# Masked attention with residual norm: pairs of projection and value items ahead of the attention matmuls

**Trace summary.** One profiled execution on the slowest core, in us unless ns is written; L12 is line 12 of the kernel. 1 busy time (PEld: TensorE's weight loads), 2 busy tenths in 40 slices (PEclk: granted clock), 3 DMA queues, 4 the chain that ended last, 5 costly groups with the idle time before them and its releaser, 6 DMA issues.

```text
span 968.0 us, 13315 instructions
## 1 busy us (share of the span) xinstructions
PE 884.2 (91%) x4504; PEld 452.1 (47%) x4504; DVE 778.2 (80%) x1840; ACT 573.1 (59%) x906; POOL 668.1 (69%) x237
## 2 busy tenths in 40 slices
PE   6899999989999899998999989998999989999874
PEld 2444454444545454454544545444444445445433
DVE  4889877888788887888787887878877887788596
ACT  4556757456774576646676475754767457662651
POOL 0057596947979299774979749695697938979514
PEclk9999999999999999999999999999999999999998
DMA  4300021000320013000140001400023000200021
GB/s 157 99 22 23 12 88 44 23 12 12 106 81 13 20 44 120 23 23 11 45 130 12 22 12 44 131 23 12 12 69 106 23 22 1 88 1 1 1 87 44
DMA packets 39825, 43.97 MB, mean 45 GB/s; under 512 B 1744, under 2 KB 35664, under 8 KB 39760
## 3 DMA queue, kind: packets, MB, share of 16 engines
q1 hardware_dynamic: 39760, 43.13, 13.9%
HBM read 34.73 MB, written 8.39 MB: 45 GB/s over the span
## 4 chain that ended last, share of the span: by engine, by line
PE 71%; DVE 18%; ACT 5%; issue 4%; DMA 1%; DVEq 0%; SPq 0%; ACTq 0%
PE ot_ps L315 22%; PE ps L299 12%; PE ps L335 11%; PE ps L325 7%; DVE ps L460 6%; PE ps L363 6%; PE ps L343 6%; PE ps L303 4%; DVE ps L439 4%; PE ps L353 3%; DVE staged L483 2%; ACT probs L618 2%; ACT staged L639 2%; DVE y L491 2%; DVE stats L495 1%
## 5 line engine op out<-in xcount | busy, mean ns | idle before, releaser
L793 POOL TENSOR_TENSOR psums<-psums,probs 128x2048 f32<-128x2048 f32 x90 | 410.1, 4557 | 59.5 <-ACT probs L618 51.9
L618 ACT ACTIVATE probs<-ps 128x512 f32<-128x512 f32 x512 | 287.1, 596 | 205.2 <-DVE ps L439 199.7
L460 DVE CUSTOM_DVE_ANT_0 ps<-ps,mask_n 128x512 f32<-128x512 f32 x512 | 341.8, 711 | 57.1 <-PE ps L325 57.0
L439 DVE TENSOR_TENSOR ps<-ps,mask_t 128x512 f32<-128x512 f32 x512 | 322.5, 697 | 9.9 <-PE ps L303 9.9
L299 PE MATMUL ps<-staged 64*128 64x512 f32 x1536 | 230.7, 404 | 31.1 <-ACT probs L618 8.7
L315 PE MATMUL ot_ps<-probs,v_sb 128*64 128x512 f32 x1024 | 247.2, 606 | 0.3
L793 POOL TENSOR_TENSOR psums<-probs 128x2048 f32<-128x2048 f32 x15 | 68.8, 4585 | 182.1 <-PE ps L353 129.0
L299 PEld LDWEIGHTS ps<-staged 64*128 64x128 f32 x1536 | 145.1, 187 | 82.5 <-issue 32.2
L325 PE MATMUL ps<-staged 64*128 64x512 f32 x512 | 124.3, 477 | 20.6 <-DVE mx L460 10.7
L315 PEld LDWEIGHTS ot_ps<-probs,v_sb 128*64 128x64 f32 x1024 | 62.7, 136 | 115.4 <-issue 95.2
L325 PEld LDWEIGHTS ps<-staged 64*128 64x128 f32 x512 | 51.7, 184 | 132.1 <-issue 58.5
(11 more groups left out here) (65 smaller groups left out, 617.4 us busy)
## 6 DMA issues: line engine op xcount, KB each, us to landing
xt_sb<-in_xt_dram SPq DMA_DIRECT2D x16, 512.0 KB, 3.5
adj_u<-in_adj_dram SPq DMA_DIRECT2D x32, 256.0 KB, 6.2
adj_u<-in_adjt_dram SPq DMA_DIRECT2D x32, 256.0 KB, 2.7
y<-in_x_dram SPq DMA_DIRECT2D x8, 1024.0 KB, 5.8
out_dram<-y SPq DMA_DIRECT2D x16, 512.0 KB, 2.9
wq<-in_wq_dram SPq DMA_DIRECT2D x1, 256.0 KB, 2.6
wk<-in_wk_dram SPq DMA_DIRECT2D x1, 256.0 KB, 5.7
wv<-in_wv_dram SPq DMA_DIRECT2D x1, 256.0 KB, 7.6
```

What stands on the lines that cost most here:

```text
L439: nc.vector.tensor_tensor(out=banks[h][:], in0=banks[h][:], in1=mask_t[:, j, f * HALF:(f + 1) * HALF], op=ALU.add).then_inc(S["masked"], 1)
L460: nc.vector.tensor_tensor_reduce(out=banks[h][:], in0=banks[h][:], in1=mask_n[:, i, f * HALF:(f + 1) * HALF], scale=1.0, scalar=-3.0e38, o ...
L618: nc.scalar.activation(probs[j % RING][:, h, f * HALF:(f + 1) * HALF], banks[h][:], ACT.Exp, scale=SCALE).then_inc(S["p_ready"], 1)
L793: nc.gpsimd.tensor_tensor(out=psums[:], in0=(probs[0] if j == 1 else psums)[:], in1=probs[j % RING][:], op=ALU.add).then_inc(S["sum_done"], 1)
```

**Old kernel.**

| | before |
|---|---|
| device time, median of 3 (lowest to highest) | 968.53 us (965.34 to 974.26) |
| profiled execution, its own time | 969.91 us |
| its span | 968.0 us |
| TensorE matmul busy | 884.2 us, 91% |
| VectorE busy | 778.2 us, 80% |
| ScalarE busy | 573.1 us, 59% |
| GpSimd busy | 668.1 us, 69% |
| TensorE share of the chain that ended last | 71% |
| VectorE share of that chain | 18% |

**Computes.**

```python
# x (8, 1024, 256) f32, adj (8, 1024, 1024) bool, Wq Wk Wv Wo (256, 256), bo (256); 4 heads of 64
q, k, v = split_heads(x @ Wq), split_heads(x @ Wk), split_heads(x @ Wv)
sim = einsum('bhid,bhjd->bhij', q, k) * 64 ** -0.5
sim = where(adj[:, None], sim, -finfo.max)
out = einsum('bhij,bhjd->bhid', softmax(sim, axis=-1), v)
y = x + merge_heads(out) @ Wo + bo
return (y - mean(y)) / sqrt(var(y) + 1e-5)      # over the last axis
```

**Patch.** The order of the items in a phase is changed, in the list that all engines share. Extra items now stand ahead of the tile's "att" instead of behind it; they come in pairs in tiles 0, 2, 4 and 6 of the first phase of a batch, and nearly so in the second, where tile 6 and tile 4 hold a value and a projection item. The transpose "mt" stands ahead of the last attention of the phase before, no value or output item stands between them and the first tile, and "raw" comes after the score units of tile 0. The third value item of a batch moves from the phase before to tile 0; for the first batch it leaves the prologue.

```diff
-    begin = {0: [("v", 3)], 1: [("o", 3)]}[pp]
     extra = {
-        0: {0: [("prj", 0)], 2: [("prj", 1)], 3: [("prj", 2)], 4: [("prj", 3)], 5: [("o", 0)], 6: [("o", 1), ("o", 2)]},
-        1: {0: [("agg", 0), ("prj", 0)], 2: [("v", 0)], 3: [("prj", 1), ("scale", 0)], 4: [("v", 1), ("scale", 2)],
-            5: [("prj", 2), ("prj", 3), ("scale", 4)], 6: [("v", 2), ("scale", 6)]},
+        0: {0: [("v", 2), ("v", 3)], 2: [("prj", 0), ("prj", 1)], 4: [("prj", 2), ("prj", 3)], 6: [("o", 0), ("o", 1)]},
+        1: {0: [("o", 2), ("o", 3), ("agg", 0)], 2: [("prj", 0), ("prj", 1)], 3: [("scale", 0)], 4: [("v", 0), ("prj", 2), ("scale", 2)],
+            5: [("scale", 4)], 6: [("v", 1), ("prj", 3), ("scale", 6)]},
     }[pp]
-    order = [("att_before", 7), ("raw", 0), ("mt", 0)] + begin
+    order = [("mt", 0), ("att_before", 7)]
     for j in range(8):
         order += [("max", (j, 0)), ("s", (j, 0)), ("s", (j, 1)), ("max", (j, 1))]
-        if j:
+        order += extra.get(j, [])
+        if j == 0:
+            order.append(("raw", 0))
+        else:
             order.append(("att", j - 1))
         if j == 1:
             order += [("l", 0), ("l", 1)]
-        order += extra.get(j, [])
         if j % 2 == 0:
             order.append(("conv", j))
     return order
...
 for _i, _more in enumerate([[("prj", 0, 1)], [("prj", 1, 1), ("conv", (2, False), 1)], [("prj", 2, 1)],
                             [("prj", 3, 1), ("conv", (3, False), 1)], [("v", 0, 1), ("conv", (0, True), 1)], [("v", 1, 1)],
-                            [("v", 2, 1), ("conv", (1, True), 1)], [("conv", (2, True), 1)]]):
+                            [("conv", (1, True), 1)], [("conv", (2, True), 1)]]):
```

**Predicted.** The prediction took TensorE to set the pace, VectorE following closely. Per phase -2 -1 +2 +1 = 0 us, give or take 1.5; leaning to -0.4 us a phase over 16 phases gave 962 us, range 944 to 982.

**After the run.** Change in run time: +1.6%.

| | before | changed |
|---|---|---|
| device time, median (lowest to highest) | 969.02 us (965.34 to 974.26) | 984.89 us (984.6 to 985.85) |
| ratio to before, 95% interval | | 1.0161 (1.0114 to 1.0209) |
| span of the profiled execution | 968.0 us | 983.0 us |
| granted clock of TensorE, mean | 0.989 | 0.988 |

The change makes the kernel 15.9 us slower. From the page of the changed kernel: busy time, then the chain that ended last, by engine.

A forecast was written before the change was run, and what follows sets the result against it.

The forecast's parts named there:

- The price of the transpose: At a phase's start, one attention instead of two covers the 3.5 us to m: up to 1.6 us exposed, perhaps 1.
- The cut: At a phase's start, exposed transpose time lowered from 1.6 to 1 us, as output items' residual work no longer sits just before.
- The gain that was set against it: At a phase's start, TensorE's 0.97 us wait on ScalarE's mrow goes, since raw copies no longer precede it: -1 us.
- Projections covered by the attention: In projection tiles, the attention's 1.9 us cover copy and subtraction: about 0.6 us saved each, 4 a phase, some 2 us.
- Empty tiles: Three tiles without items lose up to 0.8 us each to VectorE; pairs after them await banks: 2 us a phase.
- The sum: Per phase, savings and costs give -2 -1 +2 +1 = 0, give or take 1.5; over 16 phases +-24 us.
- -0.4 us a phase: Lean over all phases to a faster kernel, as savings come in every projection tile and banks partly absorb costs: 962 us.
- strongest way to the other side: Exp waits before each pair and the exposed transpose both come in full, 1.2 us more a phase: 980 us.

**Why the prediction was wrong: one swap at the phase's start cost more than all gains.**

**The main cause.** At a phase's start VectorE reduces the row maxima to m, TensorE transposes m, and VectorE spreads it into mrow. The change put the transpose ahead of the last attention of the phase before. With that swap alone undone, the changed kernel took 963.55 us instead of 984.89 us, 21.3 us less. VectorE needs about 3.5 us from the last maxima matmul to m. Two attentions (3.65 us) covered this before; afterwards one (1.94 us) did, and TensorE stood 1.63 us at the change of phase that was read, and 22.2 us at the 14 between 60 and 900 us. So the attention was taken from where it covered VectorE's work. With the items left in their old tiles, behind the attention, the new phase start alone took 983.0 us, against 970.51 us for the kernel before in the same series of runs.

What stands behind the transpose counts less. There VectorE stood 1.75 us in the changed kernel, but 1.61 us in the kernel before too, and 1.61 us with the old order and one item behind the transpose, which took 963.97 us, no more than with nothing there. Only with the new order and a further item of some 1.9 us behind it did VectorE stand 3.10 us and more, and the kernel took 993.52 us; how the longer pause costs these 8.6 us is not shown.

**The price of the transpose.** The prediction saw this wait, and gave "up to 1.6 us", then cut it to 1 because the output items' residual work would no longer sit just before. The wait is 1.63 us in both kinds of phase. VectorE was indeed idle for 0.8 us before the last tile of the phase, but within a tile it takes longer than TensorE, and from the last maxima matmul to m there are still two masks, two maxima and the reduction. The cut hid about 10 us over 16 phases. From the last maxima matmul to the next phase's first item the swap costs 1.64 us (9.40 against 7.76 us), and one batch of two phases in mid-kernel takes 117.78 us with it and 114.56 us without, 1.6 us a phase: the full price, not 1.

**The gain that was set against it.** The prediction took 1 us a phase from the wait for ScalarE's part of mrow (0.97 us at the change of phase that was read). That wait exists only where a batch goes from its first phase to its second: 7.0 us in 7 times before, which is 0.44 us a phase. The wait list, which stood among its own rows, had the count. The prediction had read one of two kinds of phase and multiplied by all sixteen.

**Projections covered by the attention.** The step said that with an item ahead of the attention the ScalarE copy and the VectorE subtraction are covered, which saves 0.6 us in each projection tile. The cover is real: a tile with one projection ahead took 7.14 us, and less the 0.80 us that it waited for a bank this is 6.34 us, about the 6.4 us that its work adds up to. But the wait is new. The item asks for its bank 1.9 us earlier, and the exp that holds it is not done. Together they are worth nothing: behind the attention the tile took 7.08 us. Four kernels with the same new phase start show what place and grouping do:

| device time | items behind the attention | ahead of it |
|---|---|---|
| one item in nearly every tile | 983.0 us | 1005.2 us |
| two items in every second tile | 985.8 us | 984.9 us |

Ahead of the attention, single items cost 22 us, all of it in the second phases of the batches (61.43 us against 58.14 us; the first ones take 59.72 against 59.80 us). Pairs have fewer such waits, 54 instead of 81 from 60 to 900 us: two tiles with one pair of projections took 13.84 us ahead and 13.79 us behind. Of the expected saving of 2 us a phase nothing was left in the time.

**Empty tiles.** The prediction charged 2 us a phase for tiles without items, up to 0.8 us each for VectorE, and for the bank that the pair behind them asks for. In the changed kernel an empty tile itself ran in 4.39 us, the 4.4 us of TensorE's work in it, and what was lost came in the pair tile (0.80 us before the pair). VectorE's lag is not needed for it: a single projection ahead of the attention waited 0.80 us in a tile before which VectorE had been idle for 0.98 us. The wait is the way from the tile's first unit to its first exp. All waits of this kind came to 41.4 us between 60 and 900 us, some 3 us a phase, so the charge was not too high; but the time does not show it, for with the same items behind the attention the kernel took 985.82 us. Pairing as such, with the items behind the attention, made 2.8 us of difference.

**The sum.** The prediction's two halves can be read apart. It let the items' saving of 2 us and the charge of 2 us for empty tiles cancel, and this held: with the new phase start in both kernels, the moved and paired items made 984.89 us of 983.0 us (ratios to the kernel before 1.0161 and 1.0123, whose intervals overlap). It let the gain of 1 us on mrow and the price of 1 us for the transpose cancel too, and this is the step that failed: the new phase start alone made 983.0 us of 970.51 us, 12.5 us more. One batch in mid-kernel went from 115.73 to 117.94 us with it, 1.1 us a phase, which is about the price of 1.6 us less the gain of 0.44 us; at the kernel's two ends the difference is smaller. On top of the zero it leaned to -0.4 us a phase, 6.4 us in all, which rested on no row, and the kernel went the other way. The "strongest way to the other side" had the transpose in full and gave 980 us (its terms add up to 981), so a price near the truth was at hand.

With the swap undone, the rest of the change is worth 0.75% (ratio to before 0.9925), some 7 us or 0.4 us a phase. That this equals the -0.4 us of the prediction, and also the 7.0 us of the old wait for ScalarE's part of mrow, is chance as far as is known: that kernel waits 7.0 us in 15 times for VectorE's part instead. What of the 7 us belongs to the later raw copies and what to pairs with places was not separated.

**Busy time as a guide.** TensorE's busy time was 863.9 us in the changed kernel and 861.9 us with the old phase start, though the times differ by 21 us; and it was 882.7 us with the paired items behind the attention, at the changed kernel's time. The Trainium skill, "Perfetto Trace Analysis", in its opening note, calls matmul busy time a bad metric for how close a kernel is to the roofline, because matmuls are pipelined; these runs agree in that it did not follow the time. The waits of TensorE by releaser, with their counts, showed the new wait for m at once, but the waits for banks beside it, nearly twice as large (41.4 against 22.2 us), were not what made the kernel slower. Only the runs told the two apart.

**What to carry to other kernels.**

Before an operation that waits on another engine is moved, measure the latency that what stood before it covers: cover belongs ahead of the wait. Then look at how long the other engine stands behind it; a pause of 1.6 us cost nothing that the time showed here, and with one twice as long the kernel was slower. When an item takes its buffer from a ring, moving it ahead also asks for the buffer earlier, so the price of the earlier request belongs in the sum beside the latency that is hidden. A wait seen once is multiplied by its count in the wait list, not by the number of phases.

**What was not expected.**

The same 4504 matmuls are recorded as 861.9 to 884.2 us busy with the order of the work alone changed. And an early item does not need a late VectorE to wait: from a tile's first maxima matmul to its first exp it took 2.65 us (537.18 to 539.83), while TensorE is through with the tile's four units in some 2.6 us and then wants the bank, which is free only when this exp ends, another 0.6 us on.
